# Two waits between the first loads of an attention kernel: the second rows after the third part of the weights, the rest after the fourth

## The diff under test

Two waits are put on SyncE among its first loads. The load of the second rows is issued when the third part of the first attention's query and key weights has landed, and the values' weights with all the loads behind them when the fourth has. The rest of the program is the same.

```diff
             for n in range(QK_SPLITS):
                 at = slice(COLS + 4 * n * P if n else 0, COLS + (4 * n + 4) * P)
                 sp.dma_start(first[:, at], t["wqk1"][:, at]).then_inc(self_loaded[n], 16)
+
+            sp.wait_ge(self_loaded[QK_SPLITS - 2], 16)
             sp.dma_start(rows_of(1), xr[:, TPG:2 * TPG, :]).then_inc(x_second, 16)
+            sp.wait_ge(self_loaded[QK_SPLITS - 1], 16)
             sp.dma_start(raw_self[:, 16:24, :], chunks("wv1")).then_inc(self_loaded[QK_SPLITS], 16)
             sp.dma_start(x[:, 2 * TPG:TILES, :], xr[:, 2 * TPG:TILES, :]).then_inc(x_rest, 16)
             sp.dma_start(flat(vecs[:]), t["vecs"]).then_inc(vecs_loaded, 16)
             sp.dma_start(wo_t["self"][:, :, :], chunks("wo1")).then_inc(wo_loaded, 16)
```

## What the kernel has to compute

```python
# first block, 16 heads of 64
x = cross_attention(ln1(x), ln1(x), wq1, wk1, wv1, wo1, bo1) + x
x = cross_attention(ln2(x), context, wq2, wk2, wv2, wo2, bo2) + x
x = geglu_ffn(ln3(x), w_geglu, b_geglu, w_ffout, b_ffout) + x
# second block, 8 heads of 128, masked by key
Q, K, V = x @ Wq, context @ Wk, context @ Wv
attn = softmax(where(mask, Q @ K.T / sqrt(128), -inf))
out = (attn @ V) @ Wo + x
return layer_norm(out) * gamma + beta
```

## Where the time went without the edit

| | |
|---|---|
| time, median of 3 runs | 238.42 us (238.38 to 238.52) |
| the profiled execution: time, span | 239.16 us, 237.2 us |
| spans of the 8 cores | 235.9 to 237.2 us |
| granted TensorE clock of the 8 cores | 0.993 to 0.999 |
| busy: TensorE matmul, weight load | 96%, 88% |
| busy: VectorE, ScalarE, GpSimd | 69%, 61%, 34% |
| chain that ended last: TensorE, VectorE, DMA | 87%, 5%, 3% |

### One profiled run, no edit

One profiled execution on the slowest core, in us unless ns is written; L12 is line 12 of the kernel. 1 busy time (PEld: TensorE's weight loads), 2 busy tenths in 40 slices (PEclk: granted clock), 3 DMA queues, 4 the chain that ended last, 5 costly groups with the idle time before them and its releaser, 6 DMA issues.

```text
span 237.2 us, 8847 instructions; the slowest of 8 cores (235.9 to 237.2 us)
## 1 busy us (share of the span) xinstructions
PE 227.3 (96%) x3872; PEld 209.9 (88%) x3872; DVE 164.3 (69%) x343; ACT 145.6 (61%) x244; POOL 81.4 (34%) x90
## 2 busy tenths in 40 slices
PE   7989999999999999999999999999999999999990
PEld 7868898999999999999999899878999998988880
DVE  2589986986856848556686656675874566878976
ACT  3448696867857858466684687349445816826381
POOL 2018459258246241430503300343225032031342
PEclk9999999999999999999999999999999999999998
DMA  6937434015024000000000000000000000000001
GB/s 130 254 117 158 132 115 70 4 61 165 3 68 115 3 3 0 6 0 3 4 3 3 4 3 0 3 3 3 3 0 3 4 0 3 3 0 25 3 21 49
DMA packets 5768, 9.16 MB, mean 39 GB/s; under 512 B 1473, under 2 KB 3521, under 8 KB 5730
## 3 DMA queue, kind: packets, MB, share of 16 engines
q1 hardware_dynamic: 5730, 8.60, 14.2%
HBM read 8.07 MB, written 0.52 MB: 36 GB/s over the span
## 4 chain that ended last, share of the span: by engine, by line
PE 87%; DVE 5%; DMA 3%; issue 1%; ACT 1%; SPq 1%; POOL 0%; DVEq 0%
PE ps_ring L243 15%; PE ps_ring L244 13%; PE ps_ring L245 13%; PE ps_ring L667 12%; PE ps_o L633 7%; PE ps_ring L602 7%; PE ps_s L576 6%; PE ps_s L591 4%; DMA raw_a<-in_wqk 3%; PE ps_ring L536 3%; PE ps_o L653 3%; PE ps_ring L505 2%; PE ps_ring L512 1%; DVE qk L866 1%; SPq L448 1%
## 5 line engine op out<-in xcount | busy, mean ns | idle before, releaser
L1135 POOL TENSOR_TENSOR prob<-prob,ssum 128x1024 f32<-128x1024 f32 (+1 forms) x24 | 38.8, 1618 | 94.2 <-DVE ssum L1031 94.2
L767 ACT ACTIVATE qk<-ps_ring 128x512 f32<-128x512 f32 (+1 forms) x65 | 38.3, 593 | 12.3 <-PE ps_ring L245 10.8
L1017 DVE TENSOR_REDUCE smax<-ps_s 128x16 f32<-128x1024 f32 (+1 forms) x24 | 25.0, 1043 | 16.6 <-PE ps_s L576 13.3
L767 ACT ACTIVATE ot<-ps_o 128x1024 f32<-128x1024 f32 x16 | 16.4, 1023 | 27.8 <-PE ps_o L633 27.8
L767 ACT ACTIVATE vt<-ps_ring 128x512 f32<-128x512 f32 x48 | 27.8, 595 | 2.9 <-PE ps_ring L245 2.3
L1029 DVE TENSOR_REDUCE ssum<-prob 128x16 f32<-128x1024 f32 (+1 forms) x24 | 24.7, 1030 | 6.3 <-ACT prob L797 6.1
L1024 DVE TENSOR_TENSOR prob<-ps_s,smax 128x1024 f32<-128x1024 f32 (+1 forms) x24 | 25.1, 1044 | 0.7
L797 ACT ACTIVATE prob<-prob 128x1024 f32<-128x1024 f32 (+1 forms) x24 | 22.0, 916 | 5.3 <-DVE prob L1024 5.1
L602 PE MATMUL ps_ring<-ident,prob 128*128 128x128 f32 x160 | 21.5, 273 | 0.0
L243 PE MATMUL ps_ring<-xt_hi,w_self_lo 128*128 128x256 f32 x64 | 19.2, 300 | 0.8 <-ACT qk L767 0.5
L576 PE MATMUL ps_s<-qk 64*64 64x64 f32 x1024 | 18.4, 219 | 0.8 <-DVE qk L866 0.7
(11 more groups left out here) (131 smaller groups left out, 587.0 us busy)
## 6 DMA issues: line engine op xcount, KB each, us to landing
raw_a<-in_wqk SPq DMA_DIRECT2D x3, 256.0 KB, 7.2
raw_a<-in_wv SPq DMA_DIRECT2D x1, 512.0 KB, 10.4
wo_self<-in_wo SPq DMA_DIRECT2D x1, 512.0 KB, 9.9
raw_b<-in_wq SPq DMA_DIRECT2D x1, 512.0 KB, 6.9
wo_cross<-in_wo SPq DMA_DIRECT2D x1, 512.0 KB, 4.5
raw_a<-in_wq SPq DMA_DIRECT2D x1, 512.0 KB, 4.0
raw_b<-in_w_geglu SPq DMA_DIRECT2D x1, 512.0 KB, 5.5
raw_b<-in_wo SPq DMA_DIRECT2D x1, 512.0 KB, 6.4
```

The lines of the kernel that those rows point to most:

```text
L767: return act.activation(dst, src, ACT.Copy)
L1017: dve.tensor_reduce(top, ps, AX_X, ALU.max).then_inc(max_done, 1)
L1135: pool.tensor_tensor(p, p, ssum[:, u % 2, 0:a.heads].unsqueeze(2).to_broadcast([P, a.heads, SEQ]), ALU.mult).then_inc(prob_ready, 1)
```

## A guess before measuring

It took the landing of the first weights to bound the kernel where the change acts. First scores 1.3 us sooner, less 0.2 us for the second rows: 238.42 - 1.1 = 237.3 us, between 236.5 and 238.6 us.

## On the chip

New time over old: 0.997, so close to no change.

With the two waits the kernel took 237.65 us (median of 9 runs, 237.39 to 238.09) against 238.43 us before, a ratio of 0.997 with a 95% interval of 0.9958 to 0.9983: 0.8 us less, and between 0.4 and 1.0 us by the interval. The profiled execution took 237.39 us, with a span of 235.5 us on its slowest core and 234.7 to 235.5 us on all eight.

A forecast was written before the change was run, and what follows sets the result against it.

The forecast's parts named there:

- What bounds the start: First weights' landing: ScalarE's in-order wait for the fourth part holds back the first queries' copy; first scores start at 16.49 us.
- The forecast landing: Fourth part of the first weights: lands at about 8.5 us instead of 10.82 us, 2.3 us sooner.
- Which loads were in the way: Second rows, values' weights and more, queued right behind the fourth part, share the rate; it takes 8.15 us.
- the gain at the first scores: Start of the first scores: near 15.2 us, 1.3 us sooner, with the 0.52 us TensorE stall gone.
- a collision of the second rows' later load: Second rows, issued near 7.2 us, must land by about 11.2 us; 0.2 us taken off for a loss there.
- The 5.6 us: Median time of the two 128 KB row loads under the old crowding; alone they should take about 3 us.
- The way to a slower kernel: Values' weights land at 18.9 us, wanted near 15.9 us: 3.0 us stall against 1.3 us gained, 240.1 us; slower 0.13.

## Review

### Why the prediction was right, and what its sum missed

**The main cause.** The kernel became faster because the third and the fourth of the four parts in which the first query and key weights come, the fourth above all, landed sooner, once 1,600 KB of loads that nobody needed yet no longer shared the queue with them. With the two waits the fourth part had landed by 8.0 to 8.6 us on the eight cores; before, in two profiles, ScalarE began to round it only at 9.3 to 10.8 us. With the two waits the kernel took 237.65 us against 238.43 us; when the fourth part was issued late, with only 128 KB of rows behind it and all larger loads still held back, it took 238.44 us.

**What bounds the start.** The prediction had ScalarE, which rounds the parts in program order, stand before the late fourth part and so hold back a copy, TensorE and VectorE behind it, and the first scores. The wait was the right one: on all 20 cores where the profiles of before and of the kernel with the late part list it, the first scores came 5.64 to 5.66 us after ScalarE began to round that part (10.84 to 16.49 us before, 11.15 to 16.80 us when it was issued late). Of the ways behind the wait, VectorE's sets the time: the chain of before runs over the part's low half, the second rows' statistics and normalisation and two copies, and TensorE's stall of 0.52 us is not in it. With the change the slowest core had no such wait, and the first scores came 7.55 us after the rounding of the first rows (7.62 to 15.17 us): TensorE's eight query pairs and the copy behind them now set the pace. That is why a part that came 2.4 us sooner on the slowest core of the profile (10.82 us, and by 8.45 us) gave 1.3 us there (16.49 and 15.17 us), as forecast.

**The third part**, which the prediction did not weigh, was late too. On the slowest core before, ScalarE waited 0.96 us for it and was done with it at 10.02 us. Had the fourth been there by then, the first scores would have come at 15.7 us (an estimate: 10.02 + 5.65), so some 0.8 of the 1.3 us on that core are the fourth part's and the rest the third's. The change brings both in time.

**The forecast landing.** The fourth part was put at 8.5 us from the rates before, on the ground that only the share of the bytes changes and not their rate. The trace agrees: 1.16 MB had moved by 8.25 us before and 1.19 MB by 8.43 us after, when that part was landing. Before, 1.92 MB had gone through when it landed. The forecast set 1,160 KB of 1,024 bytes against 1,155 KB of 1,000; in equal units 33 KB more were due after 8.25 us, some 0.2 us at the 140 GB/s of that moment, which is 8.5 us all the same.

**Which loads were in the way.** The prediction named the second rows, the values' weights and the rest together. With the second rows issued at once and only the larger loads held until the fourth part, the kernel kept the whole gain (ratio 0.9972, 0.9954 to 0.999). With everything released after the third part, the first scores started at 14.84 us in the mean of the cores, against 14.79 us with both waits; its one time, 237.42 us, gives no interval. So 128 KB of rows did no harm that these runs can show, and neither did a release after the third part.

**The term that was mis-sized** is the gain at the first scores. The prediction took 1.3 us at the start, less 0.2 us for a collision of the second rows' later load, off 238.42 us and gave 237.3 us. Its "1.3 us sooner" was read from 16.49 us, the slowest core of one profiled execution that itself took 239.16 us, 0.7 us more than the median. The forecast of 15.2 us for the new start was met (15.17 us), but the old start was not typical: profiled again, the kernel before began at 16.16 us on its slowest core and at 15.60 us in the mean, so the change brought 1.0 us on the slowest core and 0.8 us in the mean (14.79 us). The time shows 0.8 us. The 0.2 us taken off had no counterpart: with the two waits no core waited for the second rows, whose load took 2.5 us on the slowest core where 3 us had been allowed. That it made up for a part of the error is luck. The 5.6 us that the prediction read as the row loads' time before was the median of two unlike loads, 2.7 us for the first rows and 8.5 us for the second.

**What reached the end.** From the first scores to the end, the eight cores took 220.5 and 220.4 us in the two profiles of before and 220.3 us after. Over the executions that the medians count, the mean core spanned 235.94 us before (15 executions, taken beside the experiments) and 235.24 us after (9): that is 0.7 us, so nearly all of what the start gained reaches the end.

**The way to a slower kernel** did not come. It had the values' weights take 10.4 us again after their later issue. They took 6.0 us and were there at 14.45 us, 1.4 us before ScalarE wanted them at 15.89 us: the 10.4 us were for the most part time in a crowded queue, not the load's own length.

**An alternative without waits did not work.** Moving the rounding of the fourth part two copies later, with all loads as before, gave 238.33 us (ratio 1.000, 0.998 to 1.0021): the third part and on some cores the second rows, both late too, and the low half of the fourth on VectorE took the place of the old wait.

### What to carry to other kernels

Loads issued early for later use are not free when the first ones set the start: hold them back until the loads that the first engine waits for are nearly in, then check in the timeline that the first use of each held load still comes after its landing. Before sizing such a gain, look at the start on all cores and, if there is one, in a second profile; here the slowest core of one execution was off by 0.3 us, nearly half of a gain of 0.8 us. Once the late part no longer sets the pace, the next bound takes over, so the gain is the difference of the two paths and not the time by which the load came sooner.

### What the runs showed of the hardware

- Loads issued later in the same queue moved bytes before an earlier load had landed: some 0.7 MB here (1.92 MB moved, 1.19 MB needed). With the change the last of the 1.19 MB had moved by 8.2 us and the landing was seen by 8.45 us, so a part of the 0.7 MB may have gone between the last bytes and the landing. The Trainium skill, "DMA: Bandwidth & Descriptors", section "Queues, rings and completion order", says that each DMA engine takes the descriptors of a ring in order, but that completion is not first in, first out per issuing engine, since a transfer spreads over up to 16 engines. The trace fits this as to the bytes; that a later load landed before the earlier one is not shown here. Which of the engines ran behind, or whether other cores' loads had a part in it, was not tried.
- With only the second rows behind it, the fourth part's 256 KB still took 2.84 to 3.29 us from issue to landing on the eight cores; with the change the two row loads of 128 KB took 2.1 and 2.5 us on the slowest core. The Trainium skill, "DMA: Bandwidth & Descriptors", section "Anatomy of one DMA — SWDGE (gpsimd) path", puts about 2.0 us of a DMA down to a fixed cost; that is stated for loads issued by GpSimd and these are SyncE's. The row loads come near it, but no run here separates a fixed part.
- The issue itself was shorter on SyncE when fewer loads were on the way: for the row vectors 1.05 to 1.97 us on the eight cores before and 0.50 to 0.51 us after, for the output weights 0.61 to 1.71 us and 0.43 to 0.44 us. What makes it longer was not tried.
